# The first pass of a fused layer: the convolution in 32-by-32 tiles, and the units of a block in another order

### What is the reference?

```python
# x: [16, 2048, 1024] float32; each core has 2 sequences
h = rmsnorm(layernorm(x), w1)
local = causal_depthwise_conv(h, conv_w)            # 7 taps, every channel on its own
decay = clip(sigmoid(h @ Wdecay + bd), 0.05, 0.95)
gate = sigmoid(h @ Wgate + bg)
cum = exp(cumsum(log(decay)))                       # along the sequence
cum_prev = concatenate([1, cum[:-1]])
state = cumsum(gate * h / maximum(cum_prev, 1e-7)) * cum * state_scale
mem = (h @ Wk) @ M.T @ Wmem * mem_scale
mixed = layernorm(x) + concatenate([local, state, mem]) @ Wc + bc
h2 = rmsnorm(mixed, w2)
z = mixed + (silu(h2 @ Wg) * (h2 @ Wup)) @ Wdown
x = x + layernorm(z)
# then 8 experts, top 2 of them for each row, and a shared expert
x = x + layernorm(experts(layernorm(x)) + shared(layernorm(x)))
```

### Which lines change?

The convolution of four chunks is done together, twice a block, after the second and the fifth chunk: 112 matmuls of 32 by 32 weights and 512 columns, each in a tile of its own, the four row groups into banks 4 to 7. The weights are 32-wide diagonals made in one VectorE operation. The channels of the local part come out in another order, which the host's order of Wc's rows follows. The product with Wk comes after the third chunk, the transposes of the block before between later chunks. Scaling the residual rows goes from VectorE to ScalarE and adding the bias to GpSimd; row statistics are taken in two pairs. The page casts go from three a block in blocks 0 to 5 to three or four a block in blocks 1 to 5. Pages 13, 15 and 14 are each loaded when their place is free, and Ws2V later. The semaphores of the stores of mixed rows go from eight to four.

```diff
+UNITS = [("zz", 0), ("zz", 1), ("zz", 2), ("k", 0), ("zz", 3), ("zz", 4), ("h2", 0), ("zz", 5), ("h2", 1),
+         ("zz", 6), ("zz", 7)]
...
-        diags = ab.take("diags", [P, DC * 7 * P], BF16)
+        diags = ab.take("diags", [P, DC * 7, 32], BF16)
+        ab.at = max(ab.at, top + 50 * KB)
...
+            for i in range(2):
+                w.wait_ge(x1_out[i], 16 * NB)
+            w.wait_ge(xn_ready, NT - 2)
+            load_page(13)
             w.wait_ge(sh1_acc, 12)
             load_page(4)
+            w.wait_ge(x1_ready, NT)
+            load_page(15)
             x1_landed(w)
             w.wait_ge(xn_ready, NT)
-            w.wait_ge(x1_ready, NT)
-            for i in range(13, 16):
-                load_page(i)
+            load_page(14)
             store_xnT(NB - 1)
-            w.wait_ge(logit_acc, NB)
-            w.wait_ge(xnT_out, 16 * NB)
-            sp.dma_start(out=Ws2V[:], in_=scr_e[17].rearrange("p (c n) -> p c n", c=4)).then_inc(ws2_in, 16)
 
 
             for n in range(NJ):
+                if n == RANK_AT:
+                    w.wait_ge(logit_acc, NB)
+                    w.wait_ge(xnT_out, 16 * NB)
+                    sp.dma_start(out=Ws2V[:], in_=scr_e[17].rearrange("p (c n) -> p c n", c=4)).then_inc(ws2_in, 16)
...
+                for G in range(F * TPF, (F + 1) * TPF):
+                    w.wait_ge(scaled_ready, G + 1)
+                    pool.tensor_tensor(xr[:, G % 8], xr[:, G % 8], bcb[:], ALU.add).then_inc(res_ready, 1)
+                if F + 1 < NB:
...
-                if b < 6:
-                    for i in range(3 * b, 3 * b + 3):
+                if 1 <= b <= 5:
+                    for i in range(18 * (b - 1) // 5, 18 * b // 5):
...
-            def turn_h2(F, b0s):
+            def turn_h2(F, q, b0s):
+
                 w.wait_ge(h2_ready, TPF * (F + 1))
-                for p in range(4):
-                    if F < NB - 1:
-                        if p < 2:
-                            w.wait_ge(sig_ready, 2 * DC * (F + 2))
-                        else:
-                            w.wait_ge(kT_ready, 2 * (F + 1) + p - 1)
-                    turn_rows(h2, b0s[p], p).then_inc(h2T_acc, 1)
+                for k, b0 in enumerate(b0s):
+                    turn_rows(h2, b0, 2 * q + k).then_inc(h2T_acc, 1)
+
+            def pair_emptied(F, u):
+
+                if u < 0:
+                    return
+                kind, c = UNITS[u]
+                if kind == "zz":
+                    w.wait_ge(sig_ready, 2 * (F * DC + c) + 2)
+                elif kind == "k":
+                    w.wait_ge(kT_ready, 2 * (F + 1))
+                elif F:
+                    w.wait_ge(h2T_ready, DC * (F - 1) + 4 * c + 4)
+                else:
+                    pair_emptied(F, u - 2)
+
+            def convolve(F, g):
+
+
+                w.wait_ge(halo_ready, F + 1)
+                w.wait_ge(dve_setup, N_SETUP)
+                if g:
+                    w.wait_ge(loc_ready, F * DC + 4)
+                elif F > 0:
+                    w.wait_ge(mixed_ready, 2 * TPF * F)
+                for s in range(7):
+                    for ci in range(4):
+                        c = 4 * g + ci
+                        for r in range(4):
+                            rs = slice(32 * r, 32 * r + 32)
+                            i = pe.matmul(bank(4 + r)[32 * ci:32 * ci + 32, :], diags[rs, c * 7 + 6 - s],
+                                          hT[rs, c, HP - s:HP + FT - s], start=(s == 0), stop=(s == 6),
+                                          tile_position=(32 * r, 32 * ci))
+                i.then_inc(conv_acc, 1)
...
-                for c in range(DC):
-                    N = F * DC + c
-                    if c >= 2:
-                        w.wait_ge(sig_ready, 2 * (N - 1))
-                    if F == 0:
-                        w.wait_ge(wz_in[c // 4], 32)
-                    for wv, b0 in ((WdV, 2 * (c % 2)), (WgV, 2 * (c % 2) + 1)):
-                        for kc in range(DC):
-                            i = pe.matmul(bank(b0), wv[:, kc, c * P:(c + 1) * P], hT[:, kc, HP:HP + FT],
-                                          start=(kc == 0), stop=(kc == DC - 1))
-                        i.then_inc(zz_acc, 1)
-                    if c >= 2:
-                        w.wait_ge(loc_ready, N - 1)
-                    elif F > 0:
-                        w.wait_ge(mixed_ready, 2 * TPF * F)
-                    w.wait_ge(halo_ready, F + 1)
-                    w.wait_ge(dve_setup, N_SETUP)
-                    for s in range(7):
-                        idx = c * 7 + (6 - s)
-                        i = pe.matmul(bank(4 + c % 2), diags[:, idx * P:(idx + 1) * P],
-                                      hT[:, c, HP - s:HP + FT - s], start=(s == 0), stop=(s == 6))
-                    i.then_inc(conv_acc, 1)
-                if F == 0:
-                    w.wait_ge(wk_in, 16)
-                for j in range(2):
-                    w.wait_ge(sig_ready, 2 * (F * DC + 7))
-                    for kc in range(DC):
-                        i = pe.matmul(bank(j), WkV[:, kc, j * P:(j + 1) * P], hT[:, kc, HP:HP + FT],
-                                      start=(kc == 0), stop=(kc == DC - 1))
-                    i.then_inc(k_acc, 1)
+                for u, (kind, c) in enumerate(UNITS):
+                    pair_emptied(F, u - 2)
+                    b0 = 2 * (u % 2)
+                    if kind == "zz":
+                        if F == 0:
+                            w.wait_ge(wz_in[c // 4], 32)
+                        for b, wv in ((b0, WdV), (b0 + 1, WgV)):
+                            for kc in range(DC):
+                                i = pe.matmul(bank(b), wv[:, kc, c * P:(c + 1) * P], hT[:, kc, HP:HP + FT],
+                                              start=(kc == 0), stop=(kc == DC - 1))
+                            i.then_inc(zz_acc, 1)
+                        if c in (1, 4):
+                            convolve(F, c // 4)
+                    elif kind == "k":
+                        if F == 0:
+                            w.wait_ge(wk_in, 16)
+                        for j in range(2):
+                            for kc in range(DC):
+                                i = pe.matmul(bank(b0 + j), WkV[:, kc, j * P:(j + 1) * P], hT[:, kc, HP:HP + FT],
+                                              start=(kc == 0), stop=(kc == DC - 1))
+                            i.then_inc(k_acc, 1)
+                    elif F:
+                        turn_h2(F - 1, c, (b0, b0 + 1))
...
-            for idx in range(DC * 7):
-                v.tensor_scalar_mul(diags[:, idx * P:(idx + 1) * P], eye_f[:],
-                                    cw_c[:, idx:idx + 1]).then_inc(dve_setup, 1)
+            own.step(v.tensor_add(eye_s[:, 0], eye_f[:, 0:32], eye_f[:, 32:64]))
+            for q in range(2, 4):
+                own.sync()
+                own.step(v.tensor_add(eye_s[:, 0], eye_s[:, 0], eye_f[:, 32 * q:32 * q + 32]))
+            own.sync()
+            v.tensor_tensor(diags[:], *bass.broadcast_tensor_aps(eye_s[:], cw_c[:].rearrange("p (n o) -> p n o", o=1)),
+                            ALU.mult).then_inc(dve_setup, 1)
...
+                    if c in (0, 4) and F + 1 < NB:
+                        for tt in range(c // 2, c // 2 + 2):
+                            row_stats((F + 1) * TPF + tt)
                     decay(F, c)
-                    if c % 2 == 1 and F + 1 < NB:
-                        row_stats((F + 1) * TPF + c // 2)
-                if F + 1 < NB:
-                    block_stats(F + 1)
-                for tt in range(TPF):
-                    G = F * TPF + tt
-                    w.wait_ge(hn_ready, G + 1)
-                    own.step(v.scalar_tensor_tensor(xr[:, G % 8], xr[:, G % 8], R1c[:, G:G + 1], bcb[:],
-                                                    ALU.mult, ALU.add))
-
+                    if c == 5 and F + 1 < NB:
+                        block_stats(F + 1)
                 own.sync()
                 for tt in range(TPF):
                     G = F * TPF + tt
                     for hh in range(2):
                         w.wait_ge(comb_acc, 2 * G + hh + 1)
-                        v.scalar_tensor_tensor(half(xr[:, G % 8], hh), half(pairs[tt % 2], hh), NMRc[:, G:G + 1],
-                                               half(xr[:, G % 8], hh), ALU.add, ALU.add).then_inc(mixed_ready, 1)
+                        w.wait_ge(res_ready, G + 1)
+                        v.tensor_add(half(xr[:, G % 8], hh), half(pairs[tt % 2], hh),
+                                     half(xr[:, G % 8], hh)).then_inc(mixed_ready, 1)
...
-                for c in range(DC):
-                    N = F * DC + c
-                    z = c % 2
-                    if N >= 2:
-                        w.wait_ge(scan_ready, N - 1)
-                    w.wait_ge(zz_acc, 2 * N + 1)
```

(89 more changed lines are left out.)

### Where does the old version spend its time?

One profiled execution on the slowest core, in us unless ns is written; L12 is line 12 of the kernel. 1 busy time (PEld: TensorE's weight loads), 2 busy tenths in 40 slices (PEclk: granted clock), 3 DMA queues, 4 the chain that ended last, 5 costly groups with the idle time before them and its releaser, 6 DMA issues.

```text
span 2652.7 us, 37416 instructions; the slowest of 8 cores (2634.4 to 2652.7 us)
## 1 busy us (share of the span) xinstructions
PE 2499.5 (94%) x12906; PEld 1170.3 (44%) x12906; DVE 1089.0 (41%) x1753; ACT 785.0 (30%) x1242; POOL 460.9 (17%) x732
## 2 busy tenths in 40 slices
PE   4999999999899999999999999999999899989774
PEld 2444444444444444444444444444444455444321
DVE  5576666676111513315133241441422331344366
ACT  3455555554210111201102011010121344444322
POOL 2011111000100101101101011010111222355356
PEclk9999999999999999999999999999999899999877
DMA  9598888612964697795997979875676655798887
GB/s 178 101 139 127 140 142 141 114 57 68 236 181 175 215 244 211 231 234 194 228 246 220 214 228 227 237 258 210 238 269 222 211 179 180 226 278 294 264 277 228
DMA packets 152515, 534.64 MB, mean 202 GB/s; under 512 B 15623, under 2 KB 63367, under 8 KB 121232
## 3 DMA queue, kind: packets, MB, share of 16 engines
q1 hardware_dynamic: 62064, 344.70, 40.0%
q0 software_dynamic: 89984, 185.46, 34.7%
q10 hardware_dynamic: 288, 2.10, 0.2%
HBM read 471.75 MB, written 160.43 MB: 238 GB/s over the span
## 4 chain that ended last, share of the span: by engine, by line
PE 80%; DMA 9%; issue 3%; POOL 3%; DVE 2%; another core or an unknown queue 1%; ACT 1%; SPq 1%; POOLq 0%; DVEq 0%; ACTq 0%
PE pp L943 33%; PE pp L967 16%; PE pp L837 8%; PE pp L881 8%; PE pp L848 4%; PE pp L1071 3%; PE pp L1046 3%; DMA yb<-scr_y,SL 2%; DMA y<-yb 2%; PE pp L774 1%; DMA y<-yb1L 1%; PE pp L856 1%; DMA ring<-scr_w 1%; DMA h2Tin<-scr_h2T 1%
## 5 line engine op out<-in xcount | busy, mean ns | idle before, releaser
L943 PE MATMUL pp<-h2Tin,ring 128*128 128x512 bf16 x4096 | 890.4, 380 | 10.5 <-DMA ring<-scr_w 9.1
L943 PEld LDWEIGHTS pp<-h2Tin,ring 128*128 128x128 bf16 x4096 | 400.9, 98 | 494.9 <-issue 16.4
L1576 ACT ACTIVATE slu<-pp 128x512 f32<-128x512 f32 x256 | 153.2, 598 | 1040.3 <-PE pp L943 1040.3
L967 PE MATMUL pp<-ring,gT 128*128 128x512 bf16 x2048 | 443.4, 379 | 0.0
L1374 DVE TENSOR_TENSOR gT<-slu,pp 128x512 bf16<-128x512 f32 x256 | 176.1, 688 | 579.2 <-PE pp L943 559.0
L967 PEld LDWEIGHTS pp<-ring,gT 128*128 128x128 bf16 x2048 | 199.8, 98 | 239.7
L1386 DVE TENSOR_TENSOR zb<-zb,pp 128x512 f32<-128x512 f32 x64 | 44.0, 688 | 374.2 <-PE pp L967 374.2
L650 POOL TENSOR_SCALAR rz<-mvz 128x1 f32<-128x1 f32 x32 | 7.1, 221 | 913.7 <-DVE mvz L1228 913.6
L1071 PE MATMUL pp<-page,hgT 128*128 x624 | 150.8, 385 | 13.3 <-DMA page<-scr_e 6.7
L1046 PE MATMUL pp<-page,xgT 128*128 x624 | 152.3, 388 | 0.0
L837 PE MATMUL pp<-hT,WdV 128*128 128x512 bf16 x512 | 122.5, 383 | 5.3 <-ACT hT L1482 5.3
(11 more groups left out here) (204 smaller groups left out, 2547.4 us busy)
## 6 DMA issues: line engine op xcount, KB each, us to landing
ring<-scr_w SPq DMA_DIRECT2D x192, 1024.0 KB, 9.3
scr_y<-yev SPq DMA_DIRECT2D x78, 512.0 KB
xr<-x SPq DMA_DIRECT2D x32, 512.0 KB, 11.4
scr_mix<-xr SPq DMA_DIRECT2D x32, 512.0 KB, 4.5
zb<-scr_mix POOLq DMA_DIRECT2D x32, 512.0 KB, 15.1
xb<-x POOLq DMA_DIRECT2D x32, 512.0 KB, 8.6
scr_e<-W POOLq DMA_DIRECT2D x16, 1024.0 KB, 68.3
scr_x<-zb POOLq DMA_DIRECT2D x32, 512.0 KB, 6.5
```

Of the source, the lines that this page charges most:

```text
L943: i = pe.matmul(bank(2 * (fc % 2) + kind), wv[:, kc, (fc % 4) * P:(fc % 4 + 1) * P], src[:, kc, :], start=(kc == 0), stop=(kc == DC - 1))
L967: i = pe.matmul(bank(4 + tt), gT[:, 8 * q + fc, tt * P:(tt + 1) * P], wv[:, fc, :], start=(q == 0 and fc == 0), stop=(q == 3 and fc == 7))
L1576: s.activation(slu[fc % 2][:], bank(2 * (fc % 2)), AF.Silu).then_inc(silu_ready, 1)
```

### How fast was the old version?

| | before |
|---|---|
| median of 3 | 2658.27 us (2651.18 to 2660.85) |
| the profiled execution | 2654.57 us, span 2652.7 us |
| TensorE busy | 2499.5 us (94%) |
| VectorE busy | 1089.0 us (41%) |
| ScalarE busy | 785.0 us (30%) |
| GpSimd busy | 460.9 us (17%) |
| convolution matmuls, L848 | 448, 107.3 us |
| decay and gate matmuls, L837 | 1024, 243.4 us |
| combine matmuls by locT and stT, L881 | 1024, 231.4 us |
| feed-forward, L943, idle before | 10.5 us, of which 9.1 us for ring from scr_w |
| experts' output, L1071, idle before | 13.3 us, of which 6.7 us for a page from scr_e |
| granted TensorE clock of this core | 0.979 |

### Did it help?

Run time went up by 2.7%.

The change made the kernel slower: 2734.51 us median (2726.35 at the fastest) against 2659.56 us for the kernel before on the same chips, a ratio of 1.0269 with a 95% interval of 1.0226 to 1.0312.

The account below looks back on a forecast made before the run. The first pass was taken as bound by TensorE, with VectorE ending last after the change. From 2658 us, 24 (blocks), 5 (last page) and 3 (casts) came off, giving 2626 us, range 2602 to 2644.

Parts of the forecast that it names:

- The convolutions were to fall: First pass, TensorE: 224 small matmuls replace 56 full ones a block, 12.1 to 5.7 us, taking 6.4 us from TensorE.
- The issue rate: First-pass convolutions: if sixteen tiles run side by side, it sets the small matmuls' price, 25 ns each.
- The rival that they do not overlap: Convolutions: each small matmul takes 0.216 us, 48 us a block, about 2945 us; slower by over 0.5% had chance 0.08.
- VectorE's chain was to end last: First-pass block: last scaled state near 48.5 us, combine would reach it near 46 and waits 2 to 3 us.
- the block to gain 3.5 us: First pass: 3.5 us a block after the combine's wait, 24 us over seven blocks, little in the first.
- ScalarE's extra work: First pass: if it delays ScalarE's sigmoids, more than a third of TensorE's gain is lost; no size given.
- The wait for the last page: Handover to the experts: waits 6.7 us; two of three pages now start earlier, worth 5 us.
- The casts' leaving the start of the second pass: Start of second pass, where the ring waits for DMA, 9.1 us in all: worth 3 us.
- four of them in the sixth block: Page casts, sixth block: four instead of three may take back some of the 3 us; no size given.

### Why was the prediction wrong?

The forecast was 2626 us, 32 us less than before. The kernel took 2734.5 us, 75 us more.

The main cause: the change moved the bias add of the residual rows from VectorE to GpSimd, four adds of 2.8 us in each block of the first pass, and they ran in the midst of VectorE's chain of scans. Beside them four operations of VectorE took 10.8 us in place of 3.1 us, TensorE stood idle for 8.9 us ahead of its combine, and then worked for some microseconds near its lower clock. With these adds made by VectorE behind the scans the kernel took 2669.4 us, and with the same adds left on GpSimd but started after the scans 2669.6 us, against 2734.5 us: 65 us of the 75 are this collision (58 of 71 by the ratios to the kernel before, 1.0269 and 1.0050). The Trainium skill, "SBUF — State Buffer", section "Who interferes with whom", says that VectorE shares a pair of SBUF ports with GpSimd, that a VectorE instruction with two SBUF inputs contends with a GpSimd instruction that reads SBUF, and that the one that comes second is held up entirely. The traces agree: the product gt by hT, 0.69 us alone, took 2.84 us beside an add, and one slowed operation stood beside each add; an addition that read one input from PSUM took 0.65 us beside such an add as it did alone.

Point by point:

- The convolutions were to fall from 12.1 us a block to 5.7 us, at 25 ns a matmul: right in direction, too high. 112 of them took 1.71 us, so 3.4 us a block. The issue rate that the forecast took for their price did not bind: sixteen tiles started within 50 ns, and in most bursts a round of sixteen took some 216 ns, as one full matmul does. The rival that they do not overlap is out.
- VectorE's chain was to end last then, and the block to gain 3.5 us: the first half is right, the sum was mis-sized. With the collision removed and the first statistics put ahead of the third chunk, a block took 78.0 to 78.8 us, against 77.9 us before: none of TensorE's 8.7 us came through. I had put the end of the chain, the last scaled state, at 48.5 us into the block, by a start at 4.5 us and 3.7 us of statistics. The trace before has the first operation of the chain 6.3 us into the block, and the last scaled state at 51.3 us, 1.0 us before TensorE took it, so no more than about 1 us could be won. In the changed kernel the rows for the first statistics land only when the first sigmoids are ready, so those statistics are not hidden either. With 5.2 us of statistics left out of VectorE's work, and nothing else, a block took 73.5 us and the kernel 2629 to 2648 us: the chain on VectorE sets the block.
- More was to be lost if ScalarE's extra work delayed its sigmoids: the wrong helper was suspected. ScalarE's added scaling stayed in every experiment and cost nothing of that size. The adds given to GpSimd were not priced at all: that is the step that failed. GpSimd was 17% busy in the kernel before, and I took work on an idle engine for free.
- What is left of the loss once the collision is gone, 10 to 13 us, is in the first pass, which stays 19 us longer than before (695.3 against 676.4 us). On the slowest core TensorE stood still there for 13 us in four stretches, each of which ends 0.9 to 1.5 us after a 16 KB packet of instructions is in; the kernel before has no such stretch, and the forecast no such term. The traces point to late instructions; no run tests it.
- The wait for the last page, 6.7 us, was to shrink by 5 us: right within the spread. The wait fell to 1.5 us, and the stretch from the last feed-forward block to the experts' first output by 4.9 us between the slowest cores and by 2.9 us on average over the eight.
- The casts' leaving the start of the second pass was to be worth 3 us, and four of them in the sixth block might take some back: both parts exist and both were larger, -6.8 us at the start and +11.9 us in the sixth and seventh blocks, where the load of a page that waits for the last cast stands ahead of the ring's loads in one queue. Put back alone, the casts moved the median by 4 us, which the intervals do not resolve.
- The rest, 6 us less from the first expert's output to the end, says little: over the eight cores that stretch takes 560 to 569 us before and 553 to 568 us after.

### What carries over to other kernels?

Before work goes to an idle engine, look at what the busy ones do beside it: adds on GpSimd made four operations of VectorE on SBUF take three and a half times as long, and the same adds behind the scans cost no more than on VectorE (2669.6 and 2669.4 us). Before one engine's work in a loop is cut, find how far behind it the next chain ends: here the last result of VectorE's scans was ready 1 us before TensorE took it, so 8.7 us a block off TensorE were worth nothing until VectorE's chain was shortened. A load that waits for something remote should not stand in a queue ahead of loads that feed the stream.

### What did the runs show of the hardware?

Small matmuls of 32 by 32 weights and 512 columns, each in a tile of its own, ran side by side. The starts of the first sixteen of a burst lie within 50 ns. From the third block on, in the ten bursts of the profiled core that ran without a break, the first two rounds of sixteen started 226 to 227 ns apart and the later ones 215 to 217 ns, the 216 ns of one full matmul; in the four bursts of the first two blocks a round took 260 to 265 ns. With the passage to the next unit 112 of them took 1.71 us, 15 ns each, their weight loads overlapped (1.49 us for 112), while 32 narrow full-array matmuls followed each other at 25 ns in the kernel before. The collision of VectorE and GpSimd is felt on both sides: GpSimd's add took 2.77 us beside VectorE's operations and 2.35 us without. And idle time on TensorE cost more than itself: after 8.85 us of idleness the 16 matmuls behind it took 6.42 us instead of 3.62 us, at a granted clock of 0.56; after 3.46 us of it, with the adds and the statistics both moved, they took 5.30 us, at 0.71; after 1.89 us, with the statistics left out, 3.61 us. Lastly, in the first pass TensorE stood still for 1 to 10 us at a time in the middle of its work with no wait shown, and each time went on 0.6 to 1.6 us after a 16 KB packet of instructions was in.
